# Attention row sums: four key tiles for each ones-product, with accumulating DMAs in place of half of the ones-products

## What was changed

Sums are now made over four key tiles. GpSimd adds tiles 0 and 1 into `four`, tiles 2 and 3 into `later` (each for two heads at a time, so the number of additions is the same), waits for the second addition to end, and issues a DMA that adds `later` onto `four` (128 rows of 896 float32, SBUF to SBUF). TensorE waits for both such DMAs of the four tiles and makes one ones-product, up to 5 steps after the last tile instead of 3. Per group there are 6 ones-products and one for the 25th tile, where there were 12 and one. `four` holds two sums, `later` three halves; `y` and `yo` have one buffer instead of two, and their waits follow.

```diff
-        SUMS = PAIRS + 1
+        FOURS = PAIRS // 2
+        SUMS = FOURS + 1
...
-        SUM_LAG = 3
+        SUM_LAG = 5
...
-        added2 = sb("added2", [128, 6, 2, GW])
+        four = sb("four", [128, 4, 2, GW])
+        later = sb("later", [128, 3, 2, GW])
...
-                if t % 2 == 1:
-                    sums.append((n, (n // STEPS, j, t // 2)))
+                if t % 4 == 3:
+                    sums.append((n, (n // STEPS, j, t // 4)))
...
-            def sum_pair(q, j, u):
-
-                pe.wait_ge(added, q * (2 * PAIRS * NG) + 2 * (PAIRS * j + u) + 2)
-                if u == 0:
+            def sum_four(q, j, f):
+
+                for pair in range(2):
+                    pe.wait_ge(joined[f % 2][pair], 16 * (q * (FOURS * NG // 2) + (FOURS * j + f) // 2 + 1))
+                if f == 0:
                     since(pe, sums_taken, q, NG, j)
                 for hh in range(4):
                     last = pe.matmul(PS[HD * hh:HD * hh + HD, SUM, 0:GW], ones[:, :],
-                                     added2[:, (2 * (PAIRS * j + u) + hh // 2) % 6, hh % 2, :],
-                                     start=(u == 0), stop=SUM_NUMBER[j, u] == LAST_SUM[j])
+                                     four[:, 2 * (f % 2) + hh // 2, hh % 2, :],
+                                     start=(f == 0), stop=SUM_NUMBER[j, f] == LAST_SUM[j])
                 last.then_inc(summed, 1)
...
+            def add(q, j, u, pair, out):
+
+                n = KT * j + 2 * u
+                pool.wait_ge(exped, q * HS + 4 * (n + 1) + 2 * pair + 2)
+                pool.tensor_tensor(out, P[:, (2 * n + pair) % (2 * RING), :, :], P[:, (2 * n + 2 + pair) % (2 * RING), :, :],
+                                   ALU.add).then_inc(added, 1)
+
+            def join(q, j, f, pair):
+
+                number = FOURS * j + f
+                kept_in = later[:, (2 * number + pair) % 3, :, :]
+                if pair == 1:
+                    at = q * (FOURS * NG) + number - 1
+                    if not isinstance(at, int) or at >= 0:
+                        pool.wait_ge(joined[(f - 1) % 2][0], 16 * (at // 2 + 1))
+                add(q, j, 2 * f + 1, pair, kept_in)
+                pool.wait_ge(added, q * (2 * PAIRS * NG) + 2 * (PAIRS * j + 2 * f + 1) + pair + 1)
+                pool.dma_start(four[:, 2 * (f % 2) + pair, :, :].rearrange("p a n -> p (a n)"),
+                               kept_in.rearrange("p a n -> p (a n)"), accum_op=ALU.add).then_inc(joined[f % 2][pair], 16)
+
             def quad(q):
                 for j in range(NG):
-                    for u in range(PAIRS):
+                    for f in range(FOURS):
+                        before, at = divmod(FOURS * j + f - 2, FOURS * NG)
+                        since(pool, summed, q + before, SUMS * NG, SUM_NUMBER[at // FOURS, at % FOURS])
                         for pair in range(2):
...
+                            add(q, j, 2 * f, pair, four[:, 2 * (f % 2) + pair, :, :])
+                        for pair in range(2):
+                            join(q, j, f, pair)
```

More of the change, by code:

```diff
@@ L1037, in layer1_attend @@
         P = sb("P", [128, 2 * RING, 2, GW])
-        added2 = sb("added2", [128, 6, 2, GW])
+        four = sb("four", [128, 4, 2, GW])
+        later = sb("later", [128, 3, 2, GW])
         sums = sb("sums", [128, GW])
-        y = sb("y", [128, 2, GW])
-        yo = sb("yo", [128, 2, GW])
+        y = sb("y", [128, GW])
+        yo = sb("yo", [128, GW])
         PS = ctx.enter_context(nc.psum_tensor("a1_ps", [128, 8, 512], F32))
@@ L1051, in layer1_attend @@
         scored, exped, added, mixed, summed = sem("scored"), sem("exped"), sem("added"), sem("mixed"), sem("summed")
+        joined = [[sem("joined%d%d" % (w, pair)) for pair in range(2)] for w in range(2)]
         taken, sums_taken = sem("taken"), sem("sums_taken")
@@ L1148, in layer1_attend @@
                 elif part[2] % KT == KT - 1:
-                    order.append((part[1], part[2] // KT, PAIRS))
+                    order.append((part[1], part[2] // KT, FOURS))
         own = [(j, u) for quad, j, u in order if quad == 0]
@@ L1242, in quad @@
                             sp.sem_inc(steps, 1)
-                            sp.dma_start(S["y1T"][q - 1, :, GW * (NG - 1):N], yo[:, (NG - 1) % 2, :])\
+                            sp.dma_start(S["y1T"][q - 1, :, GW * (NG - 1):N], yo[:, :])\
                               .then_inc(stored[(NG - 1) % 2], 16)
@@ L1266, in quad @@
                         sp.sem_inc(steps, 1)
-                        sp.dma_start(S["y1T"][q, :, GW * (n // KT - 1):GW * (n // KT)], yo[:, (n // KT - 1) % 2, :])\
+                        sp.dma_start(S["y1T"][q, :, GW * (n // KT - 1):GW * (n // KT)], yo[:, :])\
                           .then_inc(stored[(n // KT - 1) % 2], 16)
@@ L1292, in _ @@
             sp.sem_inc(steps, 1)
-            sp.dma_start(S["y1T"][QUADS - 1, :, GW * (NG - 1):N], yo[:, (NG - 1) % 2, :])\
+            sp.dma_start(S["y1T"][QUADS - 1, :, GW * (NG - 1):N], yo[:, :])\
               .then_inc(stored[(NG - 1) % 2], 16)
@@ L1361, in mix @@
                                          P[0:rows, (2 * n + hh // 2) % (2 * RING), hh % 2, :], start=False,
-                                         stop=SUM_NUMBER[j, PAIRS] == LAST_SUM[j])
+                                         stop=SUM_NUMBER[j, FOURS] == LAST_SUM[j])
                     last.then_inc(summed, 1)
-            def sum_pair(q, j, u):
-                pe.wait_ge(added, q * (2 * PAIRS * NG) + 2 * (PAIRS * j + u) + 2)
-                if u == 0:
+            def sum_four(q, j, f):
+                for pair in range(2):
+                    pe.wait_ge(joined[f % 2][pair], 16 * (q * (FOURS * NG // 2) + (FOURS * j + f) // 2 + 1))
+                if f == 0:
                     since(pe, sums_taken, q, NG, j)
@@ L1380, in burst @@
                     else:
-                        sum_pair(q + part[1], part[2], part[3])
+                        sum_four(q + part[1], part[2], part[3])
             def quad(q, first, more):
@@ L1463, in divide @@
                 dve.wait_ge(taken, q * NG + j + 1)
-                since(dve, stored[j % 2], q, 16 * ((NG + 1 - j % 2) // 2), 16 * (j // 2))
+                w = (j - 1) % NG % 2
+                since(dve, stored[w], q, 16 * ((NG + 1 - w) // 2), 16 * ((j + 1) // 2))
                 dve.wait_ge(inverted, q * (4 * NG) + 4 * (j + 1))
-                dve.tensor_tensor(yo[:, j % 2, :], y[:, j % 2, :], sums[:, :], ALU.mult).then_inc(divided, 1)
+                dve.tensor_tensor(yo[:, :], y[:, :], sums[:, :], ALU.mult).then_inc(divided, 1)
             def quad(q, first, more):
@@ L1505, in take @@
                 act.wait_ge(mixed, q * STEPS + KT * (j + 1))
-                since(act, divided, q, NG, max(j - 1, 0))
-                act.activation(y[:, j % 2, :], PS[:, MIX, 0:GW], ACT.Copy).then_inc(taken, 1)
+                since(act, divided, q, NG, j)
+                act.activation(y[:, :], PS[:, MIX, 0:GW], ACT.Copy).then_inc(taken, 1)
             def take_sums(q, j):
@@ L1532, in quad @@
                                 if t0 == KT - 1:
-                                    act.wait_ge(summed, (q + before) * (SUMS * NG) + SUM_NUMBER[j0, PAIRS])
+                                    act.wait_ge(summed, (q + before) * (SUMS * NG) + SUM_NUMBER[j0, FOURS])
                             if t0 < KT - 1:
```

## The program it belongs to

```python
# x: (4, 56, 56, 256) -> tokens t: (4, 3136, 256), all float32
qkv = x @ w_qkv + b_qkv
q, k, v = to_heads(split(qkv))           # (4, 8, 3136, 32)
dots = einsum('bhid,bhjd->bhij', q, k) * scale
attn = softmax(dots, axis=-1)            # the row sums of exp(dots) are what the change computes anew
out = einsum('bhij,bhjd->bhid', attn, v)
```

## The kernel as it stood

| what | value |
|---|---|
| measured time, median of 3 | 7266.78 us |
| the profiled execution's own time | 7333.3 us |
| its span | 7331.5 us |
| mean granted TensorE clock | 0.965 |
| TensorE busy | 6876.9 us (94%) |
| VectorE busy | 5329.5 us (73%) |
| ScalarE busy | 4099.7 us (56%) |
| GpSimd busy | 3721.4 us (51%) |
| `P` additions on GpSimd (L1560) | 1344, 2802.3 us |
| ones-products (L1371) | 5376 matmul instructions, 644.4 us |
| DMA queues' software part (q0) | 22640 packets, 40.75 MB, 1.9% of 16 engines |

### One profiled run, no edit

The page is one execution under the profiler, slowest core; times in us unless marked ns, Lnnn a source line. Parts: engine busy times, 40 slices in busy tenths (PEclk is TensorE's granted clock), DMA queues, the critical chain, the costliest instruction groups (busy, mean ns, idle before and its releaser), DMA issues. The chain is left out here.

```text
span 7331.5 us, 131951 instructions
## 1 busy us (share of the span) xinstructions
PE 6876.9 (94%) x47464; PEld 4259.2 (58%) x47464; DVE 5329.5 (73%) x12960; ACT 4099.7 (56%) x9510; POOL 3721.4 (51%) x2394
## 2 busy tenths in 40 slices
PE   8699998989999999999999999999999998639999
PEld 5477775655555554554554555555555554538888
DVE  5599995667767776776776777776776773439998
ACT  2499992215665666666666665666666665314444
POOL 5111103325665666665666666666666663345564
PEclk9799999979999999999999999999999999769999
DMA  8534326861021012012012012003002003532221
GB/s 247 131 74 90 73 65 204 255 179 25 13 51 41 11 42 47 15 42 48 15 34 56 12 28 64 13 23 69 13 12 62 4 5 94 141 94 60 65 61 33
DMA packets 385039, 478.07 MB, mean 65 GB/s; under 512 B 64032, under 2 KB 341778, under 8 KB 380407
## 3 DMA queue, kind: packets, MB, share of 16 engines
q1 hardware_dynamic: 361735, 428.76, 22.8%
q0 software_dynamic: 22640, 40.75, 1.9%
HBM read 300.82 MB, written 188.46 MB: 67 GB/s over the span
## 5 line engine op out<-in xcount | busy, mean ns | idle before, releaser
L1432 DVE TENSOR_REDUCE a_tops<-a_ps 128x1 f32<-128x448 f32 x5600 | 3087.6, 614 | 1151.4 <-PE a_ps L1329 1130.5
L1560 POOL TENSOR_TENSOR a_added<-a_P 128x896 f32<-128x896 f32 x1344 | 2802.3, 2105 | 1767.4 <-ACT a_P L1537 1767.4
L1537 ACT ACTIVATE a_P<-a_ps 128x448 f32<-128x448 f32 (+1 forms) x5600 | 2658.3, 547 | 1809.2 <-PE a_ps L1402 1803.3
L1402 PE MATMUL a_ps<-a_qp,a_kp 98*128 98x448 f32 (+1 forms) x5600 | 2184.5, 395 | 32.3 <-ACT a_P L1537 27.4
L1329 PE MATMUL a_ps<-a_kp,a_qp 96*128 96x448 f32 x4704 | 1744.9, 381 | 0.6
L1402 PEld LDWEIGHTS a_ps<-a_qp,a_kp 98*128 98x128 f32 (+1 forms) x5600 | 1035.4, 186 | 1215.4 <-ACT a_P L1537 575.0
L1355 PE MATMUL a_ps<-a_P,a_vt 128*32 128x448 f32 (+1 forms) x11200 | 1326.1, 545 | 0.0
L1329 PEld LDWEIGHTS a_ps<-a_kp,a_qp 96*128 96x128 f32 x4704 | 878.2, 187 | 208.8 <-DVE a_tops L1432 141.9
L1371 PE MATMUL a_ps<-a_added,a_ones 128*32 128x448 f32 x5376 | 644.4, 551 | 0.0
L1355 PEld LDWEIGHTS a_ps<-a_P,a_vt 128*32 128x32 f32 (+1 forms) x11200 | 289.0, 109 | 511.0 <-ACT a_P L1537 308.5
L682 ACT ACTIVATE n_P<-n_sm,n_mx 112x280 f32<-112x280 f32 x896 | 468.0, 522 | 95.2 <-DVE n_mx L629 95.1
(11 more groups left out here) (199 smaller groups left out, 7936.0 us busy)
## 6 DMA issues: line engine op xcount, KB each, us to landing
a_qp<-scratch_q SPq DMA_DIRECT2D x168, 224.0 KB, 3.9
a_hk<-scratch_k SPq DMA_DIRECT2D x84, 392.0 KB, 6.5
a_kp<-scratch_k SPq DMA_DIRECT2D x96, 320.0 KB, 5.0
scratch_t<-o_ts SPq DMA_DIRECT2D x56, 448.0 KB, 4.2
n_vt<-scratch_vw SPq DMA_DIRECT2D x64, 343.0 KB
e_w<-in_w SPq DMA_DIRECT2D x16, 1024.0 KB
scratch_vw<-p_vs SPq DMA_DIRECT2D x56, 224.0 KB
scratch_y0T<-n_yT SPq DMA_DIRECT2D x32, 392.0 KB
```

What stands on the lines that cost most here:

```text
L1402: pe.matmul(PS[0:rows_of(t), i_s % 3, 0:GW], kp[0:98, hh, 128 * t:128 * t + rows_of(t)], qp[0:98, hh, GW * j:GW * j + GW], start=True, sto ...
L1432: dve.tensor_reduce(tops[0:rows_of(t), slot, k:k + 1], PS[0:rows_of(t), bank, 0:GW], AX_X, ALU.max).then_inc(topped, 1)
L1537: act.activation(P[0:rows_of(t), (2 * n + pair) % (2 * RING), hh % 2, :], PS[0:rows_of(t), (4 * n + hh) % 3, 0:GW], ACT.Exp).then_inc(expe ...
L1560: pool.tensor_tensor(added2[:, a % 6, :, :], P[:, (2 * n + pair) % (2 * RING), :, :], P[:, (2 * n + 2 + pair) % (2 * RING), :, :], ALU.add ...
```

## Timing with the edit

Change in run time: -2.6%.

The changed kernel took 7078.66 us (median of 4 runs, 7073.46 to 7089.03) against 7261.62 us of the kernel before in the same comparison (7249.18 to 7272.03): a ratio of 0.9742, with a 95% interval of 0.9728 to 0.9756, or 183 us less.

The account below looks back on a forecast made before the run. The prediction took TensorE to bound the kernel where the change acts: 7267 us, less 252 us for fewer ones-products, plus 20 us of stalls, gives 7035 us, between 6995 and 7150 us 8 times in 10.

Parts of the forecast that it names:

- the forecast side: Whole kernel: faster than the kernel before by over 0.3%, given a chance of 0.87.
- the stalls: In the attention: with little slack on GpSimd, some stalls of ScalarE or TensorE, worth about 20 us.
- the gain: On TensorE in the attention: 336 fewer ones-products of about 0.75 us each, 252 us saved.
- What bounds the stage: Middle of the attention: TensorE bounds it, busy 597.55 of 600 us at the full granted clock.
- GpSimd's four-step sum: Attention, per four steps: additions 8.4 us plus two DMA issues about 2.8 us, 11.2 us, fits in 11.7 us.
- the latency of the joins: Accumulating DMAs in the attention: the ring of five steps and the later ones-product should hide their latency.
- The other side: Accumulating DMA issue holds GpSimd 2.5 us or more, about 500 us more, near 7770 us; slower by over 0.3%: chance 0.10.

## Review

### Why the prediction was right, and which term was too small

The time, 7078.66 us, lies in the stated range of 6995 to 7150 us and on the forecast side. It is 44 us above the 7035 us predicted. Of these, 35 us are the stalls, which cost 55 us and not 20, and 6 us the gain, 246 us and not 252; the attention ended 190.7 us earlier while the device time fell by 183, and no run says where the other 8 us went; the kernel before was 5 us faster than the 7267 us it was counted at.

**What bounds the stage: right.** TensorE sets the time of the attention before and after, with 597.55 and 591.79 us busy in 600 at a granted clock of 1.00.

**The gain, 336 ones-products of 0.75 us, 252 us: right, and it is the main cause of the outcome.** With the accumulating DMAs taken out and only the halved ones-products left, the attention ended 245.8 us earlier than before, 0.73 us for each of the 336. With each remaining ones-product made twice and all else of the change kept, the kernel took 7307.8 us, 0.38% more than the 7280.5 us of the kernel before beside it. So the gain is TensorE's time; nothing points to another source.

**GpSimd's four-step sum, 11.2 us: right as an average, in part by luck, and no test of whether a join is in time.** Measured, an average four steps cost it 2 x 2.14 us (1440.1 / 672) and 2 x 2.25 us (1514.1 / 672) of additions, 2 x 0.87 us of issues and 2 x 0.32 us of waits in front of them. That is 11.2 us against 11.7 us of TensorE's time, but as 8.8 + 2.4 us where 8.4 + 2.8 us were summed: two errors of 0.4 us cancel. And the steps aren't equal. At the end of a quad no products for maxima are left; from one step's score products to the next are 2.47 us there (5932.95 to 5935.42 us, or 3786.89 to 3789.36 in the next timeline), so four steps with one ones-product last about 4 x 2.47 + 0.75 = 10.6 us, less than GpSimd's 11.2. At the end of the last quad it falls behind (timeline of the changed kernel):

```profile
5943.51 0.87 POOL L1572 DMA_DIRECT2D a_four<-a_later  x1 [0.30 <-POOL a_later L1559]
5944.11 2.38 POOL L1559 TENSOR_TENSOR a_later<-a_P 128x896 f32<-128x896 f32 x1
5946.79 0.87 POOL L1572 DMA_DIRECT2D a_four<-a_later  x1 [0.30 <-POOL a_later L1559]
5951.00 1.72 PE L1375 MATMUL a_ps<-a_four,a_ones 128*32 128x448 f32 x8 [5.82 <-DMA a_four<-a_later]
```

TensorE is done with all else at 5945.18 us (5951.00 - 5.82), 1.6 us before the last join is even issued, and stands for 5.82 us. This happens once in the kernel.

**The loss to stalls, put at 20 us: the term that was too small; it was 55 us.** The kernel without the DMAs ended the attention at 5902.11 us, the changed one at 5957.20. By stretches: 7 x 3.88 = 27.2 us in the groups of queries with the next quad's key and value loads, 7 x 1.04 = 7.3 us in those with the first head loads, 35 x 0.28 = 9.8 us in the other groups, 7.2 us in the last quad and 3.5 us ahead of the first store. The prediction saw one danger, too little time on GpSimd; it took the latency of the joins as hidden and did not ask what shares the DMA engines with them. The largest part, the 27 us, comes about so. Here is the group with these loads in the fourth quad of the changed kernel:

```profile
3782.83 2.11 POOL L1559 TENSOR_TENSOR a_later<-a_P 128x896 f32<-128x896 f32 x1 [0.72 <-ACT a_P L1542]
3785.24 0.87 POOL L1572 DMA_DIRECT2D a_four<-a_later  x1 [0.30 <-ACT a_P L1542]
3785.85 2.40 POOL L1559 TENSOR_TENSOR a_later<-a_P 128x896 f32<-128x896 f32 x1
3786.89 0.88 PE L1406 MATMUL a_ps<-a_qp,a_kp 98*128 98x448 f32 x3
...
3789.36 0.87 PE L1406 MATMUL a_ps<-a_qp,a_kp 98*128 98x448 f32 x3
3789.88 0.87 POOL L1572 DMA_DIRECT2D a_four<-a_later  x1 [1.63 <-ACT a_P L1542]
...
3799.95 1.72 PE L1375 MATMUL a_ps<-a_four,a_ones 128*32 128x448 f32 x8 [4.10 <-DMA a_four<-a_later]
```

and the tile view of the issue at 3789.88 us alone:

```profile
who waited for it (us, times):
  PE a_ps L1375: 4.1, 1
...
DMA to landing us min/median/max: 9.9/9.9/9.9
```

GpSimd is not behind here: it stands idle for 0.72 us before an addition, until ScalarE has made the exponentials. TensorE is ready for the ones-product at 3795.85 us (3799.95 - 4.10), 5.97 us after the join's issue, and the usual 4.2 us would have been in time. But this join landed after 9.9 us. In the same group of the other six quads the margin was 7.3 us, against 11.0 in the group after it, since the ones-product stands a fixed number of steps behind and steps are short at a quad's end; and the join landed 8.7 to 10.5 us after its issue. In all, TensorE waited for joins for 18.4 us in these seven groups.

What lengthens the landing are the loads. In a stretch as good as a group long, without key, value or head loads (transfers at 3533 to 3607 us), a join landed after 4.1 us at the median and 6.2 at most; in the one with them (3758.8 to 3842.3 us), after 5.7 and up to 9.9:

```profile
a_four<-a_later POOLq DMA_DIRECT2D x12, 448.0 KB, 5.7
a_kp<-scratch_k SPq DMA_DIRECT2D x9, 320.0 KB, 5.8
```

```profile
a_four<-a_later POOLq DMA_DIRECT2D x12, 448.0 KB, 4.1
a_qp<-scratch_q SPq DMA_DIRECT2D x3, 224.0 KB, 6.1
```

The Trainium skill, on the page "DMA: Bandwidth & Descriptors", section "SWDGE vs HWDGE vs iDMA", says that transfers issued by GpSimd and by the other engines sit in different queues of the same DMA engines, which serve them in turn. By that rule a load between two joins lengthens them, and the landing times above agree. The same page's section "Anatomy of one DMA — SWDGE (gpsimd) path" gives a fit of 2.0 us plus the bytes over 436 GB/s, an estimate of 3.05 us for 458752 bytes; the accumulating joins measured 4.2 us at the median, and the measured value is the one used here.

**A stall costs more than its own length, because TensorE's clock falls with it.** Right behind the stall above the granted clock is 0.50, the lower of the two levels (1.2 GHz instead of 2.4):

```profile
core 0: us, PE busy (x) PEld busy (x) DVE busy (x) ACT busy (x) POOL busy (x), PEclk, DMA share, GB/s
3800.00:3804.00 4.00, 4.00 (x18) 1.43 (x19) 0.00 (x0) 0.05 (x1) 1.11 (x2) 0.50 1.10 221
```

The ones-product then takes 1.72 us where it took 0.96. The mean clock over the group is 0.96 here and 0.98 in four of the other six; it stays at 1.00 in two, although TensorE waited for 1.7 and 2.6 us there. The missing clock share times the length of each group, less what of it fell into the waits, makes about 9 us more, and 18.4 + 9 us is the 27.2 us lost in these groups. In the attention of the kernel before and of the one without the DMAs the clock is 1.00 up to its last 2 us.

The 7.3 us in the groups with the first head loads are waits for joins too (7.2 us, behind landings of 11.3 to 12.8 us), and of the 7.2 us in the last quad the wait of 5.82 us above is most. Of the 9.8 us in the other groups, 3.3 us are such waits. About 10 us, spread over these groups and ahead of the first store, stand in no wait of TensorE that the profile names; they went away when GpSimd's second additions were made half as long, so they hang on GpSimd's time, and how is open.

**In the group with the key and value loads two things add up, and taking away either is enough.** With these loads cut to a small part, the group fell from 81.02 to 77.12 us and the kernel took 7055.2 us. With the second additions half as long and the loads whole, that group fell to 77.41 us, all other stretches too, and the kernel took 7029.8 us, as fast as without any of the DMAs (7030.4 us), although a join still took up to 11.6 us to land. So the lateness is a sum: a join's issue, which comes behind GpSimd's additions, plus its landing, delayed by the loads, against one fixed place in TensorE's order. What falls below that place costs nothing. With longer steps (each ones-product made twice) the five plain groups lost nothing, and the group with the key and value loads still took 84.12 us against 81.39.

**The other side, 7770 us, did not come** because the issue of an accumulating DMA of 128 rows holds GpSimd for 0.87 us, and not for the 2.5 us or more that it would have needed.

Left open: in front of 17 of the 672 issues GpSimd stood idle for 1.0 or 1.63 us instead of at most 0.32, as at 3789.88 above. It is not the loads: the same issues show it in all four kernels that have joins, 57 issues apart (1.0 us) and 110 issues apart (1.63 us), also where the loads are cut to a small part. What holds them was not tried.

### What to carry to other kernels

When work leaves the engine that bounds the kernel, price it by the length of two neighbouring steps, one with it and one without; here that gave 0.75 us where 0.73 was measured. For a DMA in the new chain, the time that an average stretch leaves to the engine that issues it is not the test. Take the margin between its issue and the moment at which the bounding engine wants its result, where that margin is smallest (here 7.3 us, against 11.0 in the group with the first head loads), and hold it against the longest landing beside the loads that run there (10.5 us), not against the median (4.2 us). A DMA that is free for most of a kernel can cost half of its total damage in one group of seven, and here a third of that came through the clock.

### What the runs showed of the hardware

- The issue of a DMA of 128 rows of 3584 bytes, SBUF to SBUF and accumulating, keeps GpSimd busy for 0.87 us (860 to 1003 ns), less than the 1.09 us of an indirect one; it lands 4.1 us after at the least, 4.2 us at the median, 12.8 us at the most.
- An addition that starts 0.60 to 0.61 us after a DMA issue, with that issue not yet at its end (3785.24 and 3785.85, 5943.51 and 5944.11 us in the timelines), takes 2.38 to 2.40 us, where the kernel before has 2.105 us on average. Without the DMAs it was 2.105 us again.
- The 672 accumulating transfers, 448 KB each, raised the DMA engines' share in a stretch of the attention from 0.14 to 0.52. The median landing of the query loads (224 KB) went with it from 3.9 to 6.0 us, and that of the key loads (320 KB) from 5.0 to 6.4 us.
- Behind a stall of TensorE of 1.5 to 4.1 us its granted clock stood at 0.50 for 3 to 7 us in five of seven groups with key and value loads; with stalls of 1.7 and 2.6 us in the other two it did not fall. At 0.50 the eight instructions of a ones-product took 1.72 us, at 1.00 0.96 us.
- The issues of accumulating DMAs on GpSimd have a pause of 1.0 us in front of one in 57 and of 1.63 us in front of one in 110, in front of the same ones in all four kernels that make them.
